# Reordering the first expert stage of a two-layer graph and mixture-of-experts kernel on eight cores

## The edit

The split of w1b moves from group 1 to groups 2 and 3 (ScalarE's copy in two halves, VectorE's remainder in four pieces). The statistics of the norm in front of group g + 2 are taken in group g, at e = 6 and 7, in place of group g + 1 at e = 0; GpSimd puts the skip of group g + 1 last in its turn. The gates' 18 steps on VectorE are placed 7, 3, 8 in place of 6, 6, 6. The turn of the post norm, and the steps that hang on it, are placed behind a step's mix in place of ahead of its hidden layer. The spread runs two experts ahead, behind the mix, in place of one ahead, before the mix. Group 1's pre steps use bank 3. In the own experts the steps of the second bias come 2 or 3 experts later.

```diff
-        def norm_stats(dve, ch, i, g, *ready, tiles=GROUP):
+        def norm_part_stats(dve, ch, i, g, mine, *ready):
             held(dve, (ch.aggregated, GROUP * i), *ready)
-            for u in range(tiles):
+            for u in mine:
                 dve.bn_stats(ch.stats[:, u, :], x[:, GROUP * g + u, :]).then_inc(ch.stats_done, 1)
+        def norm_stats(dve, ch, i, g, *ready, tiles=GROUP):
+            norm_part_stats(dve, ch, i, g, range(tiles), *ready)
+            norm_aggregate(dve, ch, i, tiles)
+        def norm_aggregate(dve, ch, i, tiles=GROUP):
             held(dve, (ch.stats_done, GROUP * i + tiles),
                  (ch.centred, GROUP * i - ch.elsewhere), (ch.var_done, i))
...
-        PRE_AT = {"stats": 0, "turn": 2, "hi": 2, "lo": 2, "gates": 3, "rows": 7}
+        PRE_AT = {"stats": 6, "turn": 2, "hi": 2, "lo": 2, "gates": 3, "cut": 6, "rows": 7}
+        GATES_AT = {3: range(0, 7), 4: range(7, 10), 5: range(10, GATE_STEPS)}
-        POST_AT = {"stats": 1, "turn": 4, "hi": 4, "lo": 4, "a": 5, "b": 6, "wh": 7}
+        POST_AT = {"stats": 1, "turn_behind": 4, "hi_behind": 4, "lo": 5, "a": 6, "b_behind": 6, "wh_behind": 7}
         POST_AT_LAST = {"stats": 1, "turn": 4, "hi": 4, "lo": 4, "b": 5, "wh": 6}
+        W1B_HI_AT = {(2, 5): 0, (2, 7): 1}
+        W1B_LO_AT = {(2, 8): 0, (3, 0): 1, (3, 3): 2, (3, 5): 3}
+        def pre_bank(g):
+            return FIRST_BANK if g == 1 else PRE_BANK
...
         (experts_pe)
-                if e + 1 < EXPERTS:
-                    spread_pe(pe, g, e + 1)
-                elif e + 1 == EXPERTS and g < LAST:
-                    spread_pe(pe, g + 1, 0)
                 if e < EXPERTS:
                     mix_pe(pe, g, e)
+                if e + 2 < EXPERTS:
+                    spread_pe(pe, g, e + 2)
+                elif e + 1 >= EXPERTS and g < LAST:
+                    spread_pe(pe, g + 1, e + 1 - EXPERTS)
+                if g > 0:
+                    post_behind_pe(pe, g - 1, e, post_at(g))
...
         (experts_act)
-                if g == 1 and e == 0:
-                    act.activation(w1b[:, 0, :], w1b_raw[:, :], ACT.Copy, scale=WSCALE).then_inc(w1b_hi, 1)
+                if (g, e) in W1B_HI_AT:
+                    half = slice(W1B_HI_AT[g, e] * EXPERTS * D, (W1B_HI_AT[g, e] + 1) * EXPERTS * D)
+                    act.activation(w1b[:, 0, half], w1b_raw[:, half], ACT.Copy, scale=WSCALE).then_inc(w1b_hi, 1)
...
         (experts_dve)
-                    if e == PRE_AT["stats"] and g > 0:
-                        norm_stats(dve, pre, g + 1, g + 1, (at[0].s["x_done"], PAIR * (g + 2)))
-                if g == 1 and e in (1, 3):
-                    half = slice((e // 2) * EXPERTS * D, (e // 2 + 1) * EXPERTS * D)
+                if (g, e) in W1B_LO_AT:
+                    k = W1B_LO_AT[g, e]
+                    piece = slice(k * EXPERTS * D // 2, (k + 1) * EXPERTS * D // 2)
...
+                if g + 2 <= LAST and e == PRE_AT["stats"]:
+                    norm_part_stats(dve, pre, g + 2, g + 2, range(GROUP), (at[0].s["x_done"], PAIR * (g + 3)))
+                if g + 2 <= LAST and e == PRE_AT["stats"] + 1:
+                    norm_aggregate(dve, pre, g + 2)
...
         (GpSimd)
                     norm_centre_gp(gp, pre, g + 1, g + 1, g + 1)
-                    skip_gp(gp, g + 1, g + 1)
                 if g > 0:
                     norm_neg_gp(gp, post, GROUPS + g - 1, g - 1)
                     norm_rstd(gp, post, GROUPS + g - 1)
                     norm_centre_gp(gp, post, GROUPS + g - 1, g - 1, g - 1)
                 if g < LAST:
                     gate_exp_gp(gp, g + 1)
+                if 0 < g < LAST:
+                    skip_gp(gp, g + 1, g + 1)
...
         (own experts, TensorE)
-                if e == 1:
+                if e == 3:
                     bias2_turn_pe(pe, OWN_BIAS_BANK, OWN)
-                if e == 3:
+                if e == 5:
                     bias2_pe(pe, OWN_BIAS_BANK, OWN)
```

More of the change, by code:

```diff
@@ L178, in two_layer_graph_moe @@
         att_neg = post.xn
+        def norm_part_stats(dve, ch, i, g, mine, *ready):
+            held(dve, (ch.aggregated, GROUP * i), *ready)
+            for u in mine:
+                dve.bn_stats(ch.stats[:, u, :], x[:, GROUP * g + u, :]).then_inc(ch.stats_done, 1)
         def norm_stats(dve, ch, i, g, *ready, tiles=GROUP):
-            held(dve, (ch.aggregated, GROUP * i), *ready)
-            for u in range(tiles):
-                dve.bn_stats(ch.stats[:, u, :], x[:, GROUP * g + u, :]).then_inc(ch.stats_done, 1)
+            norm_part_stats(dve, ch, i, g, range(tiles), *ready)
+            norm_aggregate(dve, ch, i, tiles)
+        def norm_aggregate(dve, ch, i, tiles=GROUP):
             held(dve, (ch.stats_done, GROUP * i + tiles),
@@ L1016, in attention_pe @@
             spread_pe(pe, 0, 0)
+            spread_pe(pe, 0, 1)
             turn_back_pe(pe, A, pairs - 1, 1)
@@ L1131, in experts_pe @@
                 if g < LAST and e == PRE_AT["turn"]:
-                    norm_turn(pe, pre, g + 1, PRE_BANK, (at[0].s["normed"], TILES))
+                    held(pe, (rows_copied, g + 1))
+                    norm_turn(pe, pre, g + 1, pre_bank(g + 1),
+                              *(((at[0].s["normed"], TILES),) if pre_bank(g + 1) == PRE_BANK else ()))
                 if g < LAST and e == PRE_AT["gates"]:
-                    gates_pe(pe, 0, g + 1, g + 1, PRE_BANK)
+                    gates_pe(pe, 0, g + 1, g + 1, pre_bank(g + 1))
                 if g < LAST and e == PRE_AT["rows"]:
-                    terms_turn_pe(pe, g + 1, PRE_BANK)
+                    terms_turn_pe(pe, g + 1, pre_bank(g + 1))
                 if g == 0 and e == W_A_AT:
@@ L1161, in post_pe, with post_behind_pe @@
         def post_pe(pe, j, e, when):
-            if e == when["turn"]:
+            if e == when.get("turn"):
                 post_turn_pe(pe, j)
-            if j == 0 and e == when["a"]:
+            if j == 0 and e == when.get("a"):
                 a_pe(pe)
-            if e == when["b"]:
+            if e == when.get("b"):
                 b_pe(pe, j)
-            if e == when["wh"]:
+            if e == when.get("wh"):
+                wh_pe(pe, j)
+        def post_behind_pe(pe, j, e, when):
+            if e == when.get("turn_behind"):
+                post_turn_pe(pe, j)
+            if e == when.get("b_behind"):
+                b_pe(pe, j)
+            if e == when.get("wh_behind"):
                 wh_pe(pe, j)
@@ L1174, in experts_act @@
                 if g < LAST and e == PRE_AT["hi"]:
-                    norm_hi(act, pre, g + 1, g + 1, PRE_BANK)
+                    norm_hi(act, pre, g + 1, g + 1, pre_bank(g + 1))
                 if g < LAST and e == PRE_AT["rows"]:
-                    rows_act(act, g + 1, PRE_BANK)
+                    rows_act(act, g + 1, pre_bank(g + 1))
                 if g > 0 and e == OUT_AT:
@@ L1186, in experts_act @@
                     split_act(act, early_splits[ROUTED:])
-                if g == 1 and e == 0:
-                    act.wait_ge(w1b_loaded, 16)
-                    act.activation(w1b[:, 0, :], w1b_raw[:, :], ACT.Copy, scale=WSCALE).then_inc(w1b_hi, 1)
                 if g > 0:
@@ L1195, in experts_act @@
                     fire_act(act, g + 1, e + AHEAD - EXPERTS)
+                if g > 0:
+                    post_behind_act(act, g - 1, e, post_at(g))
+                if (g, e) in W1B_HI_AT:
+                    half = slice(W1B_HI_AT[g, e] * EXPERTS * D, (W1B_HI_AT[g, e] + 1) * EXPERTS * D)
+                    act.wait_ge(w1b_loaded, 16)
+                    act.activation(w1b[:, 0, half], w1b_raw[:, half], ACT.Copy, scale=WSCALE).then_inc(w1b_hi, 1)
         LATE_ELU_AT = 1
@@ L1201, in post_act, with post_behind_act @@
         def post_act(act, j, e, when):
-            if e == when["hi"]:
+            if e == when.get("hi"):
                 norm_hi(act, post, GROUPS + j, j, POST_BANK)
-            if j == 0 and e == when["a"]:
+            if j == 0 and e == when.get("a"):
                 a_act(act)
-            if e == when["b"]:
+            if e == when.get("b"):
                 b_act(act, j)
-            if e == when["wh"]:
+            if e == when.get("wh"):
+                wh_act(act, j)
+        def post_behind_act(act, j, e, when):
+            if e == when.get("hi_behind"):
+                norm_hi(act, post, GROUPS + j, j, POST_BANK)
+            if e == when.get("b_behind"):
+                b_act(act, j)
+            if e == when.get("wh_behind"):
                 wh_act(act, j)
@@ L1224, in experts_dve @@
         def experts_dve(dve, g):
-            steps_at = {3: range(0, 6), 4: range(6, 12), 5: range(12, GATE_STEPS)}
             for e in range(EXPERTS + 1):
@@ L1231, in experts_dve @@
                 if g < LAST:
-                    if e == PRE_AT["stats"] and g > 0:
-                        norm_stats(dve, pre, g + 1, g + 1, (at[0].s["x_done"], PAIR * (g + 2)))
```

(19 more changed lines are left out.)

## The computation

```python
x = x + gat0(layernorm(x), adj, Wq, bq, Wk, bk, Wv, bv)    # masked softmax attention, 2048 x 2048
x = x + ffn0(layernorm(x), ...)                            # "first experts", below
x = x + gat1(layernorm(x), adj, W, a)                      # each core: its own 256 rows as queries
x = x + ffn1(layernorm(x), ...)                            # "own experts", each core: its own 256 rows

def ffn0(tokens):                                          # 2048 x 128
    probs = softmax(tokens @ router_w.T)
    rw, re = top_k(probs, 2); rw = rw / rw.sum(-1)
    combine = zeros((2048, 8)).at[rows, re].set(rw)
    out = tokens
    for e in range(8):
        h = gelu(tokens @ w1[e] + b1[e])                   # 128 x 128 weights
        out = out + combine[:, e:e + 1] * (h @ w2[e] + b2[e])
    return out
# ffn1: 8 experts, top 2, w1b is 128 x 256 and w2b 256 x 128 for each, relu in place of gelu
```

## Where the time went without the edit

| what | value |
|---|---|
| time, median of 3 runs | 261.36 us (261.3 to 261.51) |
| profiled execution | 260.95 us, slowest span 259.2 us (core 6) |
| spans of the eight cores | 258.2 to 259.2 us |
| granted TensorE clock | 1.0 (0.993 on core 7, 0.998 on core 0) |
| busy over the span | PE 90%, DVE 77%, ACT 59%, POOL 47% |
| 150 to 175 us of core 6 | PE 21.60, DVE 20.11, ACT 12.87, POOL 10.99 us busy |
| 175 to 200 us of core 6 | PE 22.59, DVE 18.56, ACT 11.77, POOL 10.27 us busy |
| 200 to 225 us of core 6 | PE 22.94, DVE 14.89, ACT 16.46, POOL 3.74 us busy |

### Profiler output for the unedited kernel

The page is one execution under the profiler, slowest core; times in us unless marked ns, Lnnn a source line. Parts: engine busy times, 40 slices in busy tenths (PEclk is TensorE's granted clock), DMA queues, the critical chain, the costliest instruction groups (busy, mean ns, idle before and its releaser), DMA issues. The chain is left out here.

```text
span 259.2 us, 4866 instructions; the slowest of 8 cores (258.2 to 259.2 us)
## 1 busy us (share of the span) xinstructions
PE 233.4 (90%) x1579; PEld 159.4 (62%) x1579; DVE 198.3 (77%) x620; ACT 153.5 (59%) x265; POOL 123.0 (47%) x168
## 2 busy tenths in 40 slices
PE   1889789999999998999988999779979999899795
PEld 1646547787777766877766644334534534696695
DVE  1988999889989999998869278886597376747543
ACT  1456676667686885757687665635634637763451
POOL 2899999776566898562010601681391050200100
PEclk9999999999999999999999999999999999999999
DMA  6694666264444413940000000000000000000000
GB/s 166 209 303 167 243 204 212 100 244 166 162 164 156 168 21 143 306 183 1 3 0 0 4 0 0 3 0 0 1 4 0 1 3 0 1 3 0 0 3 20
DMA packets 6798, 21.78 MB, mean 84 GB/s; under 512 B 1491, under 2 KB 4214, under 8 KB 4470
## 3 DMA queue, kind: packets, MB, share of 16 engines
q1 hardware_dynamic: 6624, 21.28, 24.0%
q10 hardware_dynamic: 150, 0.20, 0.3%
HBM read 21.35 MB, written 0.13 MB: 83 GB/s over the span
## 5 line engine op out<-in xcount | busy, mean ns | idle before, releaser
L453 POOL TENSOR_SCALAR mask_slot<-slotA 128x256 bf16<-128x256 int32 x56 | 65.1, 1162 | 22.2 <-DVE mx L499 19.1
L540 ACT ACTIVATE pT<-bank 128x512 f16<-128x512 f32 x64 | 38.0, 597 | 30.7 <-PE bank L522 30.4
L562 PE MATMUL bank<-pT,v 128*128 128x256 f16 x384 | 51.4, 273 | 0.0
L535 DVE TENSOR_TENSOR pT<-bank,pT 128x512 f16<-128x512 f32 x64 | 42.9, 685 | 9.0 <-ACT pT L540 8.0
L478 PE MATMUL bank<-xT,tT 128*128 128x512 f16 x192 | 44.1, 379 | 0.5 <-DVE tT L391 0.5
L522 PE MATMUL bank<-ident,z 128*128 128x128 f32 x256 | 38.4, 274 | 4.8 <-DVE pT L535 4.0
L562 PEld LDWEIGHTS bank<-pT,v 128*128 128x128 f16 x384 | 37.4, 98 | 3.8
L522 PEld LDWEIGHTS bank<-ident,z 128*128 128x128 f32 x256 | 29.7, 140 | 10.7 <-issue 5.9
L833 PE MATMUL bank<-hid_ring,w2a 128*128 128x512 f32 x64 | 33.6, 606 | 2.8 <-DVE hid_ring L822 2.8
L499 DVE CUSTOM_DVE_ANT_0 z<-bank,mask_slot 128x512 f32<-128x512 f32 x56 | 35.2, 684 | 0.6
L822 DVE TENSOR_TENSOR hid_ring<-hid_ring,bank 128x512 f32<-128x512 f32 x32 | 21.6, 678 | 13.5 <-PE bank L815 13.5
(11 more groups left out here) (220 smaller groups left out, 371.1 us busy)
## 6 DMA issues: line engine op xcount, KB each, us to landing
slotA<-in_adj SPq DMA_DIRECT2D x16, 1024.0 KB, 6.4
x<-in_x SPq DMA_DIRECT2D x4, 256.0 KB, 5.8
w1b_raw<-in_w1b SPq DMA_DIRECT2D x1, 1024.0 KB, 10.5
w2b<-in_w2b SPq DMA_DIRECT2D x1, 1024.0 KB, 12.5
raw<-in_w1a SPq DMA_DIRECT2D x1, 512.0 KB, 7.7
w2a<-in_w2a SPq DMA_DIRECT2D x1, 512.0 KB, 7.0
raw<-in_wqkv ACTq DMA_DIRECT2D x1, 192.0 KB, 4.5
out<-x SPq DMA_DIRECT2D x1, 128.0 KB, 1.8
```

The costliest lines, as they stand in the source:

```text
L453: return eng.tensor_scalar(mask_of(n)[:, cols], adj_slot[:, n % ADJ_RING, cols], 0.0, MASKED, ALU.is_le, ALU.mult)
L535: eng.tensor_tensor(pT16[:, u // 2, keys, 1, rows], src, pT16[:, u // 2, keys, 0, rows], ALU.subtract).then_inc(A.s[f"spilled{q % 2}"], 1)
L540: eng.activation(pT16[:, u // 2, keys, 0, rows], src, ACT.Copy).then_inc(A.s["spilled_hi"], 1)
L562: mm = pe.matmul(bank[6 + w][:, 0:PAIR * P], v16[:, j, s, :], pT16[:, w, j, t, :], start=j == 0 and n == 0, stop=j == TILES - 1 and n == 2)
```

## A guess before measuring

TensorE was taken to bound the kernel between 147 and 221 us, so only its waits could go. The terms 3.1 - 0.4 + 0.2 + 0.8 + 0.4 gave 4.1 us, so 257.3 us, range 255.6 to 259.2.

## Timing with the edit

The kernel now needs 1.1% less time.

The changed kernel takes 258.6 us (median of 4 runs, 258.38 to 258.75), the kernel before beside it 261.33 us: a ratio of 0.9888, 95% interval 0.9875 to 0.9902. It is 1.1% faster, 2.7 us, inside the range and 1.3 us short of the forecast.

A forecast was written before the change was run, and what follows sets the result against it.

The forecast's parts named there:

- the two waits of group 1 go: Group 1: TensorE's waits of 1.44 and 1.67 us for GpSimd's centred rows vanish, giving 3.1 us.
- the small product of the own rows: Group 1: with the turn later, the product for the own rows' scores may wait for VectorE's remainder, costing 0.4 us.
- in group 2 the wait that goes comes back: Group 2: the 0.48 us wait goes but returns in the next, 1.30 us; of 1.78 us about 1.6 stay.
- the chain from the output turn to the weighing: Group 2: add, statistics and scores ahead of VectorE's weighing of expert 2 are not shortened; 0.2 us enters the sum.
- the waits of 0.63 and 0.46 us late in groups 2 and 3 go: Late groups 2 and 3: mostly go, as the spread two ahead lets VectorE weigh earlier, about 0.8 us.
- the split's pieces fall where VectorE has room: Moved w1b pieces: they fall in groups where VectorE has room; no time was set against them.
- the second bias's turn in the own experts spares 0.4 us: Own experts: moving the second bias's turn spares perhaps 0.4 us.
- The way to the other side: Three group starts: late spread makes TensorE wait over 1 us each, gates' steps late too, 262.0 us; slower, chance 0.04.

## Afterwards

### Why the prediction was right in direction and 1.3 us too good

**The main cause of the outcome.** TensorE is busy without a break in the first experts except for its waits, and in group 1 it waited 1.44 and 1.67 us for rows that GpSimd had centred late. The change took both waits away: group 1 fell from 21.26 to 19.27 us on the slowest core, 1.99 of the 2.4 us gained there, and to 18.89 us on six of the others. In group 1 the split of w1b leaving VectorE is what counted most: moved out of the group alone it brought group 1 to 19.24 us, while the earlier statistics of the norm alone brought it to 20.59. For the whole kernel both count. The split moved alone gained 0.5% (ratio 0.995, 0.9931 to 0.9969), since it lost 0.53 us again in group 3, the statistics alone 0.7% (0.9929, 0.9900 to 0.9959), two thirds of it in group 2; taking either back out of the changed kernel cost it 0.65% for the split and 0.45% for the statistics. The change with all its parts gained 1.1% (0.9875 to 0.9902). Its interval touches that of the statistics alone: up to the own attention's first product with v they gained 2.0 us on the traced core and the change 2.2, because the change also moves GpSimd's skip, and that costs it 1.2 us.

**Said: the two waits of group 1 go, 3.1 us, less 0.4 us for the small product of the own rows.** Right in what happens: no wait for centred rows is left there, and the product waits 0.42 us. Wrong in why. The waits were laid to the earlier statistics, to a GpSimd that is free in time and to the later turn, with the split as a load on VectorE only. But while a piece of the split ran on VectorE, GpSimd's four centring instructions took 2.69 and 2.85 us, and 1.74 us without it. The Trainium skill, page "SBUF — State Buffer", section "Who interferes with whom", states that a VectorE instruction with two SBUF inputs contends with a GpSimd instruction that reads SBUF; the split reads w1b_raw and w1b from SBUF, and the trace agrees, with 0.95 and 1.11 us lost. The earlier statistics helped too: they come two to three steps of e sooner (the forecast said some four), and GpSimd's first centring starts 1.7 us earlier in the group. Alone, they let the centring run ahead of the pieces in 1.74 us, but left the pieces standing before the weighing. And the 0.42 us is luck: it was put down to the later turn, but with the skip back at its old place and the turn as late the product does not wait at all.

**And too large: 2.7 us forecast, 1.99 measured on the slowest core, 2.37 on six others.** Of what is missing, 0.26 us stands at the group's end, before a spread of the next group, and 0.33 us, on two cores, before expert 4's mix. The whole forecast misses more through a collision that the change itself makes. The skip's addition on GpSimd (1.27 us) now stands right behind the gates' power, for which VectorE's next gate step waits; the two start together, and the step, 4 values in each partition, takes 1.17 us in place of 0.17. The steps behind it, the norm's remainder and the weighing come about a microsecond late. With the skip put back to its old place alone, group 1 took 18.25 and group 2 19.33 us, and the kernel 257.77 us, a ratio of 0.9842 (0.9817 to 0.9867) in place of 0.9888. That is 1.2 us, nearly all of the 1.3 us by which the forecast was too good. That this kernel gained 4.1 us, the sum of the forecast, is chance: on the traced core it is 0.4 us in group 0, 3.0 in group 1, 1.2 in group 2, 0.8 lost in group 3, and 0.2 in the own experts, none of them the forecast's term. The Trainium skill, page "VectorE: DVE Perf Modes", section "Mode 2×_2P", lets an instruction with one SBUF source and an SBUF result use both of VectorE's read ports. The Trainium skill, page "SBUF — State Buffer", section "Who interferes with whom", has an instruction in that mode contend with GpSimd, and the one that comes second stand still; the step does have one SBUF source, began 0.13 us behind the skip and ended with it, but the mode itself is in no row.

**Said: in group 2 the wait that goes comes back, since the chain from the output turn to the weighing is not shortened, and 0.2 us are gained there; most of the 0.63 us before expert 5's mix goes too.** Measured 0.60 us in all. The failed step is "is not shortened": from the output addition to the weighing of expert 2 it was 4.26 us before (186.64 to 190.90) and 3.19 us after (184.49 to 187.68), because the second masking of the own scores took 1.74 us beside GpSimd's skip and takes 0.69 us without it. First two lines before, last line after:

```profile
188.84 1.58 POOL L776 TENSOR_TENSOR x<-x,pre_xn 128x512 f32<-128x512 f32 x1
189.22 1.74 DVE L1289 CUSTOM_DVE_ANT_0 z<-z,mask_own 128x512 f32<-128x512 f32 x1
...
187.06 0.69 DVE L1332 CUSTOM_DVE_ANT_0 z<-z,mask_own 128x512 f32<-128x512 f32 x1
```

A slow instance of an instruction stood in the trace before and was read as its price. So the two waits of 1.78 us became one of 1.16, a gain of 0.62 us in place of 0.2. The 0.63 us before expert 5's mix went as forecast, but 0.35 us came before expert 6's, for the gate step above, and 0.27 us before a spread at the group's end.

**Said: the waits of 0.63 and 0.46 us late in groups 2 and 3 go, 0.8 us, and the split's pieces fall where VectorE has room.** For group 3 this had the wrong sign. From there to the own attention's first product with v the kernel lost 0.75 us (19.20 to 19.95). VectorE had room, but one piece again ran beside the centring, 2.26 us in place of 1.74; with that piece moved to where GpSimd is idle, 0.52 us of the 0.75 came back. The rest fits the spread that now stands in front of the output turn (0.22 us from its start to the turn's), but was not tried alone. And the 0.46 us before the last mix was not on the path: it lies behind the projection product of group 2's rows, which ScalarE's copy, table load (1.28 us) and exponentials follow, 6.63 us from that product to the first product with v before and 6.64 us after. When the 0.46 us went, 0.53 us appeared before the turns of z. In this stretch only what TensorE gains ahead of that product counts.

**Said: the second bias's turn in the own experts spares 0.4 us.** 0.19 us from logits to the last addition, where nothing else was changed: half the size.

**Not said:** group 0 gained 0.38 us, where a 0.26 us wait for the weighing went. The runs with the old order of spread and mix kept 16.15 us there, and all with the new one 15.8; the other parts that moved with that order were not tried alone.

**The way to the other side**, waits of over a microsecond at each group start behind the late spread, did not come: at two starts TensorE lost 0.26 us (the spread waits for ScalarE's copy of the gate rows, which stands behind its score activations), no more.

### What to carry to other kernels

Where VectorE and GpSimd work side by side, compare the length of the same instruction over its instances before you price anything: one that takes 1.74 us here and 2.69 us there is telling of a partner, and moving either is worth as much as removing a wait. A piece of work moved to an engine that "has room" must be laid against what the other engine does at that moment, not against the share of busy time. And when two causes hold up the same engine, removing one alone shows the other: put each back by itself, and do each by itself, before you name a main cause. Read the lengths on all cores: one core alone can show a collision that most of them miss.

### What the runs showed of the hardware that was not expected

- A VectorE instruction on 4 values per partition took 1.17 us when it began 0.13 us behind a GpSimd addition of 1.27 us over SBUF, and 0.17 us otherwise.
- Four GpSimd centring instructions of 128 x 128 took 1.74 to 1.80 us with no piece of the split beside them, 2.26 us beside a VectorE piece of 0.68 us, and 2.69 and 2.85 us beside pieces of 1.29 and 1.22 us. A piece with GpSimd idle took 1.22 us as well (the split put back), so in these cases it is GpSimd that waits, by three quarters to nine tenths of the piece.
- The masking of the own scores (two SBUF inputs, 128 x 512) took 0.69 us alone and 1.74 us when GpSimd's skip was running.
- Whether VectorE or GpSimd loses can differ from core to core in one execution. Where two gate steps with two SBUF inputs took 0.41 and 0.40 us (cores 1 and 6 of the changed kernel), GpSimd's centring beside them took 1.74 us; on the other six they took 0.19 and 0.24, and the centring 1.79 to 1.80 us.
- TensorE's clock fell behind a wait, though on one core of eight. In the execution profiled with the statistics moved alone, core 4 waited 1.26 us up to 176.3 us, as the other cores did; its granted clock then was 0.50, the lower of the two levels (1.2 GHz), from 177 to 180 us, and its group 1 took 22.29 us in place of 20.59. With the split moved alone, core 3 had 0.50 from 191 to 193 us behind a wait of 1.30 us, and its group 2 took 21.40 us in place of 20.56. These were the slowest cores of the two executions, at 258.9 and 259.1 us; why only one core fell is not shown.
